# Projection's input turned by VectorE block transposes and transfers within SBUF that ScalarE issues, in place of TensorE transposes; eight PSUM banks for the products

## The edit

All chunks but the first are no longer turned by TensorE. x is loaded so that partition 32a + i of tile t holds row 128a + 32t + i of the chunk. VectorE turns each normalised tile in blocks of 32x32 into `turned` (the memory of `at`), 16 transfers that ScalarE issues after the third evacuation move the blocks to their partitions in `x_t` (the memory of `bt`), and ScalarE and VectorE split `x_t` into the high and low parts around evacuations 7 and 8. The products use eight banks in place of six; the first chunk is still turned by TensorE, through two of these. Hunks are parted by "..."; empty lines are left out.

```diff
     NOUT = 2 * KT
     PIECES = 3 * KT
+    BANKS = 8
+    BLOCKS = P // DH
+    MOVES = BLOCKS * BLOCKS
+    MOVE, SPLIT = 3, (7, 8)
     with ExitStack() as ctx:
         sb = lambda n, s, d: ctx.enter_context(nc.sbuf_tensor(n, s, d))
         sem = lambda n: ctx.enter_context(nc.semaphore(n))
...
         ve = [sb(f"ve{u}", [P, TILES], F32) for u in range(2)]
         rstd = [sb(f"rstd{u}", [P, TILES], F32) for u in range(2)]
         mhalf = sb("mhalf_a", [P, TILES], F32)
-        pt = [ctx.enter_context(nc.psum_tensor(f"pt{i}", [P, KT, P], F32)) for i in range(2)]
-        po = [ctx.enter_context(nc.psum_tensor(f"po{i}", [P, D], F32)) for i in range(6)]
+        po = [ctx.enter_context(nc.psum_tensor(f"po{i}", [P, D], F32)) for i in range(BANKS)]
+        pt = [p[:].rearrange("p (a n) -> p a n", a=KT) for p in po[BANKS - 2:]]
+        turned, x_t = at[:].rearrange("p k (b t i) -> p (k b) t i", b=BLOCKS, t=TILES), bt
         zero = sb("zero", [P, D], F32)
         negs = sb("negs", [1, HALF], F32)
...
         spec_mm, odd_copied, spec_sum = sem("spec_mm"), sem("odd_copied"), sem("spec_sum")
         m_scaled, row_made = sem("m_scaled"), sem("row_made")
         m_sum, split_hi, split_lo = sem("m_sum"), sem("split_hi"), sem("split_lo")
-        banks = [*(p[:].rearrange("p a n -> p (a n)") for p in pt), *(p[:] for p in po)]
+        turn_done, moved = sem("turn_done"), sem("moved")
+        banks = [p[:] for p in po]
         x_v = x.rearrange("b (n p) d -> p (b n) d", p=P)
+        bank = lambda o, u: (o + u * (NOUT + TILES)) % BANKS
+        x_rows = x.rearrange("b n d -> (b n) d")
         def at_least(eng, s, per, c, off):
...
             @block.sync
             def _(sp):
+                def load_x(c, u):
+
+                    for a in range(BLOCKS):
+                        sp.dma_start(xb[u][a * DH:(a + 1) * DH, :, :],
+                                     x_rows[bass.ds(c * CHUNK + a * P, P), :].rearrange("(t i) d -> i t d", i=DH)).then_inc(x_loaded[u], 16)
+
                 def piece(n):
                     if n >= TILES:
...
                         sp.dma_start(ident[:], ident_d).then_inc(ident_loaded, 16)
                 for n in range(TILES):
                     piece(n)
-                sp.dma_start(xb[1][:], x_v[:, TILES:2 * TILES, :]).then_inc(x_loaded[1], 16)
+                load_x(1, 1)
                 for n in range(TILES, PIECES):
                     piece(n)
...
                 def body(c, u, follow):
                     if follow == 2:
-                        sp.wait_ge(t_done, c * TILES + TILES)
-                        sp.dma_start(xb[u][:], x_v[:, bass.ds((c + 2) * TILES, TILES), :]).then_inc(x_loaded[u], 16)
-
+                        if isinstance(c, int) and c == 0:
+                            sp.wait_ge(t_done, TILES)
+                        else:
+                            sp.wait_ge(turn_done, c * TILES)
+                        load_x(c + 2, u)
                     sp.wait_ge(ev_act, c * (NOUT + TILES) + NOUT + TILES)
                     sp.wait_ge(ev_dve, c * NOUT + NOUT)
                     pad_at = c * CHUNK + (c // CPB) * (PSEQ - SEQ) + HALF
...
                 def load_spectral():
                     rows = lambda src: src.rearrange("(a p) n -> p a n", p=P)
-                    sp.wait_ge(t_done, NCHUNK * TILES)
+                    sp.wait_ge(turn_done, (NCHUNK - 1) * TILES)
                     sp.dma_start(wr[:], rows(w_real)).then_inc(spec_loaded[0], 16)
                     sp.dma_start(wi[:], rows(w_imag)).then_inc(spec_loaded[0], 16)
                     sp.wait_ge(stored[0], 16 * 5 * NCHUNK // 2)
...
                     act.wait_ge(raw_loaded[n % TILES], 16 * (n // TILES + 1))
                     nc.scalar.activation(w_hi[:, kt, part * D:(part + 1) * D], w_raw[:, n % TILES, :], ACT.Copy).then_inc(w_hi_done, 1)
-                def t_evac(c, u, t):
-
-                    act.wait_ge(t_done, c * TILES + t + 1)
-                    if t == 0:
+                def first_hi(t):
+
+                    act.wait_ge(t_done, t + 1)
+                    nc.scalar.activation(ht_hi[0][:, :, t * P:(t + 1) * P], pt[t % 2], ACT.Copy).then_inc(t_hi, 1)
+
+                def move(c):
+
+                    act.wait_ge(turn_done, c * TILES)
+                    act.wait_ge(t_lo, c * TILES)
+                    for a in range(BLOCKS):
+                        for b in range(BLOCKS):
+                            act.dma_start(x_t[b * DH:(b + 1) * DH, :, a * P:(a + 1) * P],
+                                          turned[a * DH:(a + 1) * DH, b::BLOCKS, :, :].rearrange("j k t i -> j k (t i)")).then_inc(moved, 16)
+
+                def split(c, u, k):
+
+                    if k == 0:
+                        act.wait_ge(moved, c * (16 * MOVES))
                         at_least(act, mm_done, NOUT + TILES, c, -(NOUT + TILES))
-                    nc.scalar.activation(ht_hi[u][:, :, t * P:(t + 1) * P], pt[t % 2][:], ACT.Copy).then_inc(t_hi, 1)
+                    nc.scalar.activation(ht_hi[u][:, k, :], x_t[:, k, :], ACT.Copy).then_inc(t_hi, 1)
                 def body(c, u, follow):
...
                         act.wait_ge(stored[u], (c // 2) * 80)
                         act.wait_ge(kg_copied, c * 2 - 2)
                     for o in range(NOUT + TILES):
-                        if follow and o % 3 == 2:
-                            t_evac(c + 1, 1 - u, o // 3)
+                        if follow and o == MOVE:
+                            move(c + 1)
+                        if follow and o in SPLIT:
+                            split(c + 1, 1 - u, 2 * o - 2 * SPLIT[0])
+                            split(c + 1, 1 - u, 2 * o - 2 * SPLIT[0] + 1)
                         act.wait_ge(mm_done, c * (NOUT + TILES) + o + 1)
                         dst = o_hi[u][:, o, :] if o < NOUT else o_v[u][:, o - NOUT, :]
-                        nc.scalar.activation(dst, po[o % 6][:], ACT.Copy).then_inc(ev_act, 1)
+                        nc.scalar.activation(dst, po[bank(o, u)][:], ACT.Copy).then_inc(ev_act, 1)
                         if isinstance(c, int) and c == 0 and o < KT:
                             piece(2 * KT + o)
...
                     for n in range(KT):
                         piece(n)
                     for t in range(TILES):
-                        t_evac(0, 0, t)
+                        first_hi(t)
                     for n in range(KT, 2 * KT):
                         piece(n)
...
                     if isinstance(c, int) and c == 0:
                         dve.wait_ge(first_loaded[t], 16)
                     elif t == 0:
-                        dve.wait_ge(x_loaded[u], (c // 2) * 16 + 16 * u)
+                        dve.wait_ge(x_loaded[u], (c // 2) * (16 * BLOCKS) + 16 * BLOCKS * u)
                     nc.vector.bn_stats(bn[u][:, t, :], xb[u][:, t, :]).then_inc(bn_done, 1)
                     dve.wait_ge(bn_done, c * TILES + t + 1)
                     dve.sem_inc(held, 1)
...
                     nc.vector.tensor_scalar(xb[u][:, t, :], xb[u][:, t, :], mv[u][:, t, 0:1], rstd[u][:, t:t + 1],
                                             ALU.subtract, ALU.mult).then_inc(xn_done, 1)
-                def t_evac(c, u, t):
-
-                    dve.wait_ge(t_hi, c * TILES + t + 1)
-                    if t == 0:
+                def first_lo(t):
+
+                    dve.wait_ge(t_hi, t + 1)
+                    nc.vector.tensor_tensor(ht_lo[0][:, :, t * P:(t + 1) * P], pt[t % 2], ht_hi[0][:, :, t * P:(t + 1) * P].bitcast(F32),
+                                            ALU.subtract).then_inc(t_lo, 1)
+
+                def turn(c, u, t):
+
+                    dve.wait_ge(xn_done, c * TILES + t + 1)
+                    nc.vector.transpose(turned[:, :, t, :], xb[u][:, t, :].rearrange("p (b i) -> p b i", i=DH)).then_inc(turn_done, 1)
+
+                def split(c, u, k):
+
+                    dve.wait_ge(t_hi, c * TILES + k + 1)
+                    if k == 0:
                         at_least(dve, mm_done, NOUT + TILES, c, -(NOUT + TILES))
-                    nc.vector.tensor_tensor(ht_lo[u][:, :, t * P:(t + 1) * P], pt[t % 2][:],
-                                            ht_hi[u][:, :, t * P:(t + 1) * P].bitcast(F32), ALU.subtract).then_inc(t_lo, 1)
+                    nc.vector.tensor_tensor(ht_lo[u][:, k, :], x_t[:, k, :], ht_hi[u][:, k, :].bitcast(F32), ALU.subtract).then_inc(t_lo, 1)
                 def first():
                     for t in range(TILES):
...
                     for n in range(KT):
                         piece(n)
                     for t in range(TILES):
-                        t_evac(0, 0, t)
+                        first_lo(t)
                     for n in range(KT, 2 * KT):
                         piece(n)
                     for t in range(TILES):
...
                 def body(c, u, follow):
                     if follow:
+                        norm(c + 1, 1 - u, 0)
```

(33 more changed lines are left out.)

## The program it belongs to

```python
def _layernorm(x, axis=-1, eps=1e-05):
    m = jnp.mean(x, axis=axis, keepdims=True)
    v = jnp.var(x, axis=axis, keepdims=True)
    return (x - m) / jnp.sqrt(v + eps)

# _L0_attn_ref(_layernorm(x), w_qkv, w_out, b_out):
    qkv = (x @ w_qkv).reshape(B, N, 3, H, Dh)
    q, k, v = (qkv[:, :, 0], qkv[:, :, 1], qkv[:, :, 2])
    ...   # softmax over a window of 64 keys, and over every 64th key; both outputs are summed
    return out @ w_out + b_out

# reference:
    x = x + _layernorm(_L0_attn_ref(_layernorm(x, axis=-1), L0_attn_w_qkv, L0_attn_w_out, L0_attn_b_out), axis=-1)
    x = x + _layernorm(_L0_ffn_ref(_layernorm(x, axis=-1), L0_ffn_w_freq_real, L0_ffn_w_freq_imag, L0_ffn_bias), axis=-1)
```

## Baseline

| what | value |
|---|---|
| time, median of 3 runs | 3730.59 us (3727.56 to 3732.28) |
| profiled execution, own time | 3731.16 us |
| profiled execution, span | 3728.6 us |
| TensorE busy over the span | 3652.7 us, 98% |
| VectorE, ScalarE, GpSimd busy | 62%, 43%, 52% |
| transfers in all | 571.20 MB, 420883 packets |

### One profiled run, no edit

The page is one execution under the profiler, slowest core; times in us unless marked ns, Lnnn a source line. Parts: engine busy times, 40 slices in busy tenths (PEclk is TensorE's granted clock), DMA queues, the critical chain, the costliest instruction groups (busy, mean ns, idle before and its releaser), DMA issues.

```text
span 3728.6 us, 77177 instructions
## 1 busy us (share of the span) xinstructions
PE 3652.7 (98%) x28480; PEld 2682.6 (72%) x28480; DVE 2318.0 (62%) x5354; ACT 1596.2 (43%) x3110; POOL 1938.8 (52%) x3091
## 2 busy tenths in 40 slices
PE   8999999999998899999999999999999999999997
PEld 6888888888886567766667666666766666666665
DVE  4333333333334577777777777777777777777774
ACT  3222222222222355555555555555555555555553
POOL 0000000000000477777777777777777777777776
PEclk9999999999998999999999999999999999999999
DMA  4554554554457666666666666666666666666641
GB/s 146 203 189 160 191 198 163 179 202 171 167 211 185 131 141 144 139 145 152 151 141 141 141 150 150 144 140 143 150 146 145 141 149 147 141 145 143 150 111 40
DMA packets 420883, 571.20 MB, mean 153 GB/s; under 512 B 41656, under 2 KB 187208, under 8 KB 420568
## 3 DMA queue, kind: packets, MB, share of 16 engines
q1 hardware_dynamic: 412024, 564.79, 58.0%
q10 hardware_dynamic: 8256, 2.16, 0.3%
q0 software_dynamic: 288, 0.08, 0.0%
HBM read 361.59 MB, written 203.23 MB: 151 GB/s over the span
## 4 chain that ended last, share of the span: by engine, by line
PE 63%; POOL 1%; ACTq 1%; ACT 0%; DVE 0%; issue 0%; POOLq 0%
PE ps_misc L1056 19%; PE ps_max L974 10%; PE ps_sc L996 6%; PE ps_o L1028 6%; PE ps_max L977 5%; PE ps_s L1028 4%; PE ps_sc L1010 4%; PE ps_o L1040 3%; PE ps_s L1034 3%; PE ps_sc L1065 1%; ACTq L842 1%; PE ps_sc L983 1%; PE ps_sc L1004 1%; ACT qk L819 0%; POOL rsb L752 0%
## 5 line engine op out<-in xcount | busy, mean ns | idle before, releaser
L885 DVE TENSOR_REDUCE mx<-ps_max 128x2 f32<-128x256 f32 (+1 forms) x1365 | 485.5, 356 | 494.2 <-PE ps_max L977 471.0
L819 ACT ACTIVATE qk<-ps_sc 128x384 f32<-128x384 f32 (+1 forms) x1024 | 419.3, 461 | 669.1 <-PE ps_sc L996 662.3
L451 PE MATMUL po<-ht_hi,w_both 128*128 128x512 f32 x2048 | 655.1, 394 | 1.5 <-ACT ht_hi L276 1.5
L886 DVE TENSOR_REDUCE mx<-ps_max 128x2 f32<-128x384 f32 (+1 forms) x1365 | 612.6, 449 | 0.0
L451 PEld LDWEIGHTS po<-ht_hi,w_both 128*128 128x128 f32 x2048 | 385.7, 188 | 81.3 <-ACT ht_hi L276 1.8
L761 POOL TENSOR_SCALAR_AFFINE_SELECT qk<-qk 128x512 f32<-128x512 f32 (+1 forms) x512 | 299.9, 586 | 196.0 <-ACT qk L819 196.0
L451 PE MATMUL po<-ht_lo,w_both 128*128 128x512 f32 x1024 | 399.8, 390 | 0.0
L832 ACT ACTIVATE v<-ps_sc 128x512 f32<-128x512 f32 x512 | 298.6, 597 | 151.1 <-PE ps_sc L1010 149.3
L977 PE MATMUL ps_max<-mask,ident_b 128*128 128x192 bf16 x2048 | 352.7, 254 | 0.0
L764 POOL TENSOR_SCALAR_AFFINE_SELECT qk<-qk 128x512 f32<-128x512 f32 x512 | 326.4, 637 | 35.0
L810 ACT ACTIVATE xb<-xb,nmb,rsb 128x512 f32<-128x512 f32 x384 | 311.2, 811 | 74.3 <-POOL nmb L754 74.3
(11 more groups left out here) (154 smaller groups left out, 7677.5 us busy)
## 6 DMA issues: line engine op xcount, KB each, us to landing
w_both<-q_hi_d SPq DMA_DIRECT2D x256, 256.0 KB
ks<-k_hi_d SPq DMA_DIRECT2D x128, 288.0 KB
xb<-in_L_attn_x SPq DMA_DIRECT2D x132, 256.0 KB, 3.4
q_lo_d<-o_lo SPq DMA_DIRECT2D x32, 1024.0 KB, 8.7
k_lo_d<-o_lo SPq DMA_DIRECT2D x32, 1024.0 KB, 10.1
w_both<-q_lo_d SPq DMA_DIRECT2D x128, 256.0 KB
vw<-v_d SPq DMA_DIRECT2D x128, 256.0 KB, 2.9
out<-xb SPq DMA_DIRECT2D x128, 256.0 KB, 3.3
```

What stands on the lines that cost most here:

```text
L451: last = nc.tensor.matmul(po[o % 6][:], wa[:, k, o * P:(o + 1) * P], ha[u][:, k, :], start=start, stop=stop)
L819: nc.scalar.activation(p_loc[:, i, 2 * hp:2 * hp + 2, lo:MW], ps_sc[n % 2][:, 0:2 * MW].rearrange("p (h n) -> p h n", h=2)[:, :, lo:MW], A ...
L885: nc.vector.tensor_reduce(mx[s % 2][:, 1, h:h + n, tile], ps_max[:, b:b + n, MW:MW + NGLOB], axis=AX.X, op=ALU.max)
L886: last = nc.vector.tensor_reduce(mx[s % 2][:, 0, h:h + n, tile], ps_max[:, b:b + n, 0:MW], axis=AX.X, op=ALU.max)
```

## Measured

| what | before | with the change |
|---|---|---|
| time, median of 4 runs | 3731.44 us (3727.56 to 3733.32) | 3673.42 us (3669.21 to 3676.89) |
| profiled execution, span | 3728.6 us | 3667.5 us |
| TensorE matmul instructions | 28480 | 27984 |
| transfers in all | 571.20 MB, 420883 packets | 603.75 MB, 493796 packets |

What follows compares the result with a forecast made beforehand. The prediction took TensorE to bound the projection, busy 400.00 of 400 us. Taking 61 us of transposes from 3730.6 us gave 3670 us; with 1 or 2 us for waits it predicted 3671 us, range 3656 to 3712.

Steps and rivals of the forecast that it cites:

- A group of four transposes costs TensorE 0.49 us, and 31 chunks of four groups 61 us: Steady projection: evacuations lie 3.20 us apart with a group between, 2.72 without; removing four groups from 31 chunks saves 61 us.
- VectorE has room for four block transposes: Projection: block transposes of 0.70 us each add 2.8 us a chunk to VectorE, busy 152 of 400 us, so they fit.
- 16 issues take ScalarE 9.4 us, and eight banks hold that: Each chunk: issuing the moves takes about 9.4 us of ScalarE; TensorE advances three to four products, which eight banks hold.
- The last move lands before 27 us and the splits end about 4 us later, ahead of the boundary at 32.6 us: Each chunk: moves start near 10 us, are issued by 20, land before 27; splits need some 4 us more.
- the sum: Whole kernel: 3730.6 - 61 = 3670 us, attention unchanged, plus 1 or 2 us for waits at the ends.
- The packets cost at most 92 ns and add at most 12 us of transfer time a chunk: Transfer engines, each chunk: 2048 packets of 512 B add at most 12 us to 17.6, narrowly fitting 32.6 us.
- The strongest way to a slower kernel: Chunk boundaries: packets of about 150 ns need some 37 us a chunk, TensorE waits, about 3800 us; chance of slower 0.13.

## Afterwards

### Why the prediction was right, and which term was mis-sized

The main cause of the 58 us is that TensorE no longer makes 31 x 16 transposes in a stage that it limits. With those transposes left out of the kernel before, and only the waits on them tied to the normalisation instead, the time fell by 59.1 us (3727.27 to 3668.21 us).

- **A group of four transposes costs TensorE 0.49 us, and 31 chunks of four groups 61 us.** Right, a little high. It was read from the distance of ScalarE's evacuations, 3.20 us with a group between and 2.72 us without, and not from the transposes' own durations, which overlap their neighbours. The two distances differ by 0.48 us, which gives 59.5 us. Attention began 59.6 us earlier in the kernel with only the transposes left out.
- **VectorE has room for four block transposes.** Right: they took 0.695 us each (0.70 expected), and VectorE's share of the stage rose from 38% to 44%. The Trainium skill, page "VectorE: DVE Perf Modes", section "The three transpose paths", says that VectorE turns 32x32 blocks only; hence the 16 transfers, which put the blocks in their places. No run here turns a larger piece on VectorE.
- **16 issues take ScalarE 9.4 us, and eight banks hold that.** The issue was mis-sized, the banks were right. The issues took 15.33 us, as they began early, among the chunk's stores and loads: the first five took 8.1 us, up to 17 us of the chunk, and the eleven behind them 0.66 us each. Started 16.8 us into the chunk, all 16 took 10.46 us. Eight banks did hold even 15.3 us. The same kernel with six banks in rotation did not: the time was 3745.98 us, 19 us above the kernel before, with TensorE standing 1.8 us in each chunk and its clock lowered after ten of the 30 stalls. So the banks bring nothing themselves, yet without them the change would have lost.
- **The last move lands before 27 us and the splits end about 4 us later, ahead of the boundary at 32.6 us.** Optimistic. The last move landed near 28.5 us and the splits ended at 32.45 us of 32.69. That left no slack, since the last 0.24 us are what TensorE takes to start once the splits are done. At about 20 of 31 boundaries it waited: 6.9 us in all, where the sum had 1 or 2 us. This is the term that was mis-sized. Without the moves, or with them issued one product later, these waits are gone from the trace and attention starts 5.4 to 5.7 us earlier.
- **The packets cost at most 92 ns and add at most 12 us of transfer time a chunk.** The bound held with room: 42 ns a packet, about 6 us a chunk. The Trainium skill, page "DMA: Bandwidth & Descriptors", section "Why small descriptors are slow (HBM only)", exempts transfers within SBUF from the penalty of small descriptors. The trace does not settle that: a packet of the moves (456 bytes on average) took 42 ns and one of the other queue, to or from DRAM (1954 bytes), 100 ns, so the small ones are cheaper apiece and 1.8 times dearer per byte.
- **The strongest way to a slower kernel** was packets of 150 ns and a saturated DMA. It did not occur, as its packet cost was over three times the measured one. What would have made the kernel slower was the other resource that the moves hold, ScalarE's time, had the banks stayed at six.
- **The sum.** The transposes gave 59.6 us and the waits took 5.4 us back, so the projection ends 54.2 us earlier and attention starts 54.7 us earlier, where the forecast had about 60 us. The rest of the 58 us is in the attention stage, whose code did not change and whose length in these traces runs from 2507 to 2517 us from kernel to kernel. In the two profiled executions this stage is 6.4 us shorter with the change; the stretches at a lower granted clock come to about 17 us of it before and 13 us with the change (length times what the clock lacks to its full level), and why they differ is open. No term forecast this part, so that the total came within 3 us of the forecast is partly luck.

One step of the reading after the result also fell. As the splits ended only 0.2 us ahead of TensorE's next chunk, it seemed that moves issued one product (2.7 us) later must cost some 78 us. They cost nothing (3667.29 us, against 3673.42 us for the change), since a later start mostly skips slow issues. A slack found in one chain says what a delay costs only if the length of its links does not depend on when they start.

### What to carry to other kernels

Read the price of work on the limiting engine from the distance of its consumers with and without it, and expect no more back than that price. When such work is moved to engines with room, work out for each helper how long it is deaf to its other duties, and give the limiting engine as many buffers as that takes: here 15.3 us of issuing needed more than six banks of 2.72 us each. Try a later place for a batch of small transfers that falls into a burst of large ones: issuing and landing both got shorter here, and a start one product later even won back the waits (attention 5.4 us earlier). There is an end to it: three products later the waits were 14.2 us, double those of the change.

### What the runs showed of the hardware that was not expected

- **Issuing a transfer can take two to four times as long beside another queue's burst.** ScalarE's issue of a 64 KB transfer took 0.62 to 0.66 us, but 1.4 to 2.9 us in the first 17 us of a chunk, in which SyncE's queue moved most of its 6 MB. A busy other queue alone does not do it: issues took 0.65 us in a stretch of 4 us in which that queue's packets filled 105% of the transfer engines' time. What does was not found. Landing took 2.6 us (median) with the moves started late and 6.0 us in the change. The Trainium skill, page "DMA: Bandwidth & Descriptors", section "Rules for kernel authors", says that transfers issued from several engines run on the same 16 DMA engines and interleave, and that spreading them only saves issue time; the trace agrees with the longer landing, and shows that the issue time itself can suffer too.
- **TensorE's clock can be lowered after a stall of 1.75 us.** With six banks the granted clock was 1.00 up to the stall and 0.57 in the 4 us from 686 us on, then 1.00 again; after a stall of 1.90 us at 650.09 us it stayed at 1.00. Of the 30 stalls ten were followed by a lowered clock, and with eight banks, without these stalls, the clock was 1.00 from 200 to 1000 us; what tells the ten apart was not tried.
